# The first image's scores as a plain product, and an earlier load of X, in a single-core attention block

## The edit

The first image (b = 0) gets functions of its own, `first` on TensorE, ScalarE and VectorE, in place of `body(0, True)`. Its scores are the plain product: for each of eight row tiles, both halves of the keys against all four channel chunks, with no S and T sums and no partial results to add. Its row maximum is one reduction over both banks. The semaphores that the later images count on are raised by hand. In the set-up, X's load on the sync queue is issued before w_pt's, and VectorE takes X's moments, its statistics, the low parts of G, the normalised X and its low parts before the products with w_pt and the bias columns. Images 1 to 15 keep their code; the end of an image is moved into a function `finish`.

```diff
@@ -214,6 +217,20 @@
             at = (LEFT[name] * KH + kk) * GW + p % 2 * P
             return operand[:, p // 2, at:at + P]
 
+        def first_all(operand, chunk, half):
+
+            at = (KC * half + chunk) * GW
+            return operand[:, :, at:at + GW]
+
+        def first_tile(operand, chunk, n):
+            at = (KC * (n % 2) + chunk) * GW + n // 2 % 2 * P
+            return operand[:, n // 2 // 2, at:at + P]
+
+        def first_banks(n):
+
+            at = n // 2 % 2 * 4 + n % 2 * 2
+            return ps[:, at:at + 2, :].rearrange("p a i -> p (a i)")
+
         def right(xs, tvs, name, kk):
             if name in RIGHT:
                 return tvs[:, RIGHT[name] * KH + kk, :]
@@ -320,9 +334,9 @@
             sp.dma_start(vec[:], vecs).then_inc(s_vec, 16)
             for k in range(KC):
                 sp.dma_start(w_q[:, k, :], wq[k * P:(k + 1) * P, :]).then_inc(s_wq[k], 16)
-            sp.dma_start(w_pt[:], wpt.rearrange("(k p) c -> p k c", p=P)).then_inc(s_wpt, 16)
             for k in range(0, KC, 2):
                 sp.dma_start(x_in[:, k, :], image_rows(x, 0, k)).then_inc(s_x[k], 16)
+            sp.dma_start(w_pt[:], wpt.rearrange("(k p) c -> p k c", p=P)).then_inc(s_wpt, 16)
             body(0, True)
             with nc.sync.Fori(1, B - 1) as b:
                 body(b, True)
@@ -464,6 +473,43 @@
                             last.then_inc(s_o, 1)
                     if j < NT - 1:
                         last.then_inc(s_vfree, 1)
+
+            def first_u(half, chunk):
+                pe.wait_ge(s_wlo, KC * half + chunk + 1)
+                cols = slice(chunk * P, (chunk + 1) * P)
+                pix = slice(half * HN, (half + 1) * HN)
+                for k in range(KC):
+                    if half == 0 and chunk == 0:
+                        pe.wait_ge(s_xlo, k + 1)
+                    last = three(ps[:, KC * half + chunk, :], g_hi[:, k, cols], g_lo[:, k, cols], x_hi[:, k, pix],
+                                 x_lo[:, k, pix], k == 0, k == KC - 1)
+                last.then_inc(s_u0, 1)
+
+            def first_scores(n):
+                if n < 4:
+                    pe.wait_ge(s_u0lo, KC * (n % 2) + KC)
+                else:
+                    pe.wait_ge(s_exp, n - 3)
+                for half in range(2):
+                    keys = slice(half * HN, (half + 1) * HN)
+                    for c in range(KC):
+                        last = three(ps[:, n // 2 % 2 * 4 + n % 2 * 2 + half, :], first_tile(up_hi, c, n),
+                                     first_tile(up_lo, c, n), x_hi[:, c, keys], x_lo[:, c, keys], c == 0, c == KC - 1)
+                last.then_inc(s_e0, 1)
+
+            def first():
+                for half in range(2):
+                    for chunk in range(KC):
+                        first_u(half, chunk)
+                for n in range(NT):
+                    first_scores(n)
+                for j in range(NT):
+                    v_turn(0, j)
+                o_by_chunk(0, 0)
+                o_by_key(0, 1)
+                pe.sem_inc(s_u, 8)
+                for n in s_prod:
+                    pe.sem_inc(s_prod[n], PAIRS)
 
             def body(b, has_next):
                 for kk in range(KH):
@@ -513,7 +559,7 @@
                                             start=(k == 0), stop=(k == KC - 1))
                 last.then_inc(s_m, 1)
             pe.wait_ge(s_wlo, KC)
-            body(0, True)
+            first()
             with nc.tensor.Fori(1, B - 1) as b:
                 body(b, True)
             body(B - 1, False)
@@ -582,7 +628,10 @@
 
             def split_pt(b, n):
                 act.wait_ge(s_fetch, 16 * (NT * b + n + 1))
-                act.wait_ge(s_prod[4], PAIRS * b + 2 * (n // HT) + 2)
+                if at_start(b):
+                    act.wait_ge(s_e0, HT * (n // HT) + HT)
+                else:
+                    act.wait_ge(s_prod[4], PAIRS * b + 2 * (n // HT) + 2)
                 nc.scalar.activation(pt_tile(up_hi, n), fetched(n), ACT.Copy).then_inc(s_pthi, 1)
 
             def split_v(b, j):
...
+            def first():
+                for half in range(2):
+                    for chunk in range(KC):
+                        act.wait_ge(s_u0, KC * half + chunk + 1)
+                        nc.scalar.activation(first_all(up_hi, chunk, half), by_half(ps[:, KC * half + chunk, :]),
+                                             ACT.Identity, bias=u_bias[:, chunk:chunk + 1]).then_inc(s_u0hi, 1)
+                for n in range(4):
+                    exponent(0, n)
+                split_pt(0, 0)
+                split_pt(0, 1)
+                exponent(0, 4)
+                split_pt(0, 2)
+                exponent(0, 5)
+                split_pt(0, 3)
+                exponent(0, 6)
+                split_v(0, 0)
+                split_pt(0, 4)
+                exponent(0, 7)
+                split_v(0, 1)
+                split_v(0, 2)
+                split_pt(0, 5)
+                split_v(0, 3)
+                split_v(0, 4)
+                split_pt(0, 6)
+                split_v(0, 5)
+                split_v(0, 6)
+                split_v(0, 7)
+                split_pt(0, 7)
+                next_image(1)
 
@@ -658,13 +739,14 @@
                 split_x(0, k)
             for g in range(KC):
                 split_weight(m_hi, g, 1.0, s_m, 4)
-            for name in RIGHT:
-                for kk in range(KH):
-                    split_t(0, name, kk, first=True)
             act.wait_ge(s_bias, 2)
             act.wait_ge(s_bdot, 3 * KC)
-            act.wait_ge(s_tlo, 8)
-            body(0, True)
+            act.sem_inc(s_thi, 8)
+            act.sem_inc(s_w12, KH)
+            act.sem_inc(s_uhi, 14)
+            for copied in (s_s1, s_s12, s_s125):
+                act.sem_inc(copied, PAIRS)
+            first()
             with nc.scalar.Fori(1, B - 1) as b:
                 body(b, True)
             body(B - 1, False)
...
+            def first_u(half, chunk):
+                turn = KC * half + chunk
+                dve.wait_ge(s_u0hi, turn + 1)
+                nc.vector.scalar_tensor_tensor(out=first_all(up_lo, chunk, half), in0=by_half(ps[:, turn, :]),
+                                               scalar=u_bias[:, chunk:chunk + 1],
+                                               in1=first_all(up_hi, chunk, half).bitcast(F32), op0=ALU.add,
+                                               op1=ALU.subtract).then_inc(s_u0lo, 1)
+
+            def first_max(n):
+                dve.wait_ge(s_e0, n + 1)
+                nc.vector.tensor_reduce(row_max[:, n % 2:n % 2 + 1], first_banks(n), AX.X, ALU.max).then_inc(s_max0, 1)
+                dve.wait_ge(s_max0, n + 1)
+                shift(n)
+
+            def first():
+                dve.wait_ge(s_bias, 8)
+                for k in range(KC):
+                    add_kdot(0, k, x_in[:, 0, :])
+                for chunk in range(KC):
+                    first_u(0, chunk)
+                image_sums(0, x_in[:, 0, :])
+                for chunk in range(KC):
+                    first_u(1, chunk)
+                for n in range(NT):
+                    first_max(n)
+                    if n >= 1:
+                        transpose_blocks(0, n - 1)
+                    if n == 4:
+                        split_pt(0, 0)
+                    if n == 5:
+                        split_pt(0, 1)
+                        split_pt(0, 2)
+                    if n == 6:
+                        split_pt(0, 3)
+                    inverse(0, n)
+                split_v(0, 0)
+                transpose_blocks(0, 7)
+                split_v(0, 1)
+                split_pt(0, 4)
+                split_v(0, 2)
+                moments(1, 0)
+                split_v(0, 3)
+                split_pt(0, 5)
+                moments(1, 1)
+                split_v(0, 4)
+                split_v(0, 5)
+                split_pt(0, 6)
+                split_v(0, 6)
+                split_v(0, 7)
+                split_pt(0, 7)
+                moments(1, 2)
+                moments(1, 3)
+                group_stats(1)
+                finish(0, True)
+
@@ -996,6 +1133,17 @@
             for k in range(KC):
                 bias_product(0, w_k, s_wk[k], BQ, k, 2 * k - 1)
                 bias_product(1, w_q, s_wq[k], BK, k, 2 * k)
+            for k in range(KC):
+                moments(0, k)
+            dve.wait_ge(s_const, 5)
+            group_stats(0)
+            for g in range(2):
+                split_weight(g_hi, g_lo, g, SCALE, g, 0)
+            centre(0)
+            for g in range(2, KC):
+                split_weight(g_hi, g_lo, g, SCALE, g, 0)
+            for k in range(KC):
+                split_x(0, k)
             for k in range(KC):
                 bias_product(2, w_pt, s_wpt, BV, k, 2 * KC + k)
             dve.wait_ge(s_bdot, 3 * KC)
@@ -1015,26 +1163,15 @@
             dve.wait_ge(s_bias, 7)
```

(100 more changed lines are left out.)

## The computation

```python
xn = group_norm(x, gn_gamma, gn_beta)
q = conv1x1(xn, wq, bq).reshape(B, C, H * W)
k = conv1x1(xn, wk, bk).reshape(B, C, H * W)
v = conv1x1(xn, wv, bv).reshape(B, C, H * W)
scale = C ** (-0.5)
energy = jnp.einsum('bci,bcj->bij', q, k) * scale
attn = jax.nn.softmax(energy, axis=-1)
out = jnp.einsum('bij,bcj->bci', attn, v).reshape(B, C, H, W)
out = conv1x1(out, wp, bp)
return out + residual
```

## The kernel as it stood

| | before |
|---|---|
| time, median of 3 | 2074.81 us |
| profiled execution, time | 2075.33 us |
| its span | 2073.5 us |
| TensorE busy | 2048.0 us, 99% of the span |
| TensorE weight load busy | 1673.8 us, 81% |
| VectorE busy | 1573.8 us, 76% |
| ScalarE busy | 774.5 us, 37% |
| DMA, mean over the span | 116 GB/s |
| granted TensorE clock, mean | 0.997 |

### One profiled run, no edit

One profiled execution on the slowest core, in us unless ns is written; L12 is line 12 of the kernel. 1 busy time (PEld: TensorE's weight loads), 2 busy tenths in 40 slices (PEclk: granted clock), 3 DMA queues, 4 the chain that ended last, 5 costly groups with the idle time before them and its releaser, 6 DMA issues.

```text
span 2073.5 us, 26612 instructions
## 1 busy us (share of the span) xinstructions
PE 2048.0 (99%) x8906; PEld 1673.8 (81%) x8906; DVE 1573.8 (76%) x2790; ACT 774.5 (37%) x1161; POOL 20.3 (1%) x41
## 2 busy tenths in 40 slices
PE   8899999999999999999999999999999999999999
PEld 4778878888888888888888888888888888888887
DVE  7887786868869687786877868688796877968772
ACT  2433424334243343424434243342433434244340
POOL 0000000000000000000000000000000000000000
PEclk9999999999999999999999999999999999999999
DMA  3252433515334252332524335153341533325143
GB/s 122 87 166 73 139 105 103 155 66 169 115 91 132 70 177 99 112 110 92 176 76 135 105 105 157 66 164 120 88 134 66 174 106 111 111 92 177 36 133 112
DMA packets 173449, 239.99 MB, mean 116 GB/s; under 512 B 15664, under 2 KB 146736, under 8 KB 173360
## 3 DMA queue, kind: packets, MB, share of 16 engines
q1 hardware_dynamic: 171968, 236.00, 36.2%
q10 hardware_dynamic: 1392, 3.15, 0.4%
HBM read 138.42 MB, written 100.66 MB: 115 GB/s over the span
## 4 chain that ended last, share of the span: by engine, by line
PE 58%; DVE 17%; DMA 12%; SPq 5%; issue 3%; ACT 1%; DVEq 0%; ACTq 0%
PE ps L358 19%; PE ps L360 19%; PE ps L359 19%; DMA scratch<-blocks_out 12%; DVE blocks_out L856 7%; SPq L265 5%; DVE bn L678 3%; DVE tv_lo L867 2%; DVE up_lo L862 2%; DVE prob L849 1%; DVE ps L831 1%; DVE max_part L821 0%; ACT tv_hi L590 0%; DVE neg_shift L840 0%; DVE row_inv L847 0%
## 5 line engine op out<-in xcount | busy, mean ns | idle before, releaser
L358 PE MATMUL ps<-up_hi,tv_hi 128*128 128x512 f32 x1024 | 400.1, 391 | 7.2 <-DVE tv_lo L867 7.1
L359 PE MATMUL ps<-up_lo,tv_hi 128*128 128x512 f32 x1024 | 398.5, 389 | 0.0
L360 PE MATMUL ps<-up_hi,tv_lo 128*128 128x512 f32 x1024 | 398.5, 389 | 0.0
L358 PEld LDWEIGHTS ps<-up_hi,tv_hi 128*128 128x128 f32 x1024 | 192.2, 188 | 53.3 <-DVE tv_lo L867 13.6
L856 DVE STREAM_TRANSPOSE blocks_out<-prob 128x1024 f32<-128x1024 f32 x128 | 159.4, 1246 | 97.8 <-DMA scratch<-blocks_out 94.2
L360 PEld LDWEIGHTS ps<-up_hi,tv_lo 128*128 128x128 f32 x1024 | 192.2, 188 | 39.9
L359 PEld LDWEIGHTS ps<-up_lo,tv_hi 128*128 128x128 f32 x1024 | 192.2, 188 | 39.5
L586 ACT ACTIVATE up_hi<-blocks_in 128x1024 fp32r<-128x1024 f32 x128 | 135.5, 1059 | 219.6 <-DMA blocks_in<-scratch 219.5
L358 PE MATMUL ps<-x_hi,g_hi 128*128 128x512 f32 x512 | 200.0, 391 | 6.1 <-DVE x_lo L724 6.1
L358 PE MATMUL ps<-m_hi,x_hi 128*128 128x512 f32 x512 | 201.0, 393 | 0.8 <-ACT prob L579 0.6
L605 ACT ACTIVATE tv_hi<-x_in 128x512 fp32r<-128x512 f32 x120 | 75.3, 633 | 335.9 <-PE ps L360 200.6
(11 more groups left out here) (117 smaller groups left out, 3115.5 us busy)
## 6 DMA issues: line engine op xcount, KB each, us to landing
scratch<-blocks_out SPq DMA_DIRECT2D x512, 128.0 KB, 2.9
blocks_in<-scratch SPq DMA_DIRECT2D x128, 512.0 KB, 3.3
x_in<-x SPq DMA_DIRECT2D x62, 512.0 KB, 5.4
res<-x SPq DMA_DIRECT2D x64, 256.0 KB, 3.8
blocks_in<-x SPq DMA_DIRECT2D x64, 256.0 KB, 3.8
out<-res SPq DMA_DIRECT2D x64, 256.0 KB, 2.7
out<-blocks_in SPq DMA_DIRECT2D x64, 256.0 KB, 2.9
w_k<-wk ACTq DMA_DIRECT2D x4, 256.0 KB, 5.2
```

What stands on the lines that cost most here:

```text
L358: nc.tensor.matmul(acc, left_hi, right_hi, start=start, stop=False, skip_group_check=adds)
L359: nc.tensor.matmul(acc, left_hi, right_lo, start=False, stop=False, skip_group_check=adds)
L360: return nc.tensor.matmul(acc, left_lo, right_hi, start=False, stop=stop, skip_group_check=adds)
```

## A guess before measuring

TensorE, 99% busy, was taken to bound the kernel. Two waits and two clock losses less the added matmuls, 6.1 + 5.8 + 1.9 + 2.3 - 5.4 = 10.7 us, less about 0.5 us for w_pt, gave 2064.6 us (2062.0 to 2068.0).

## Measured

Run time went down by 0.64%.

The changed kernel takes 2062.05 us, the median of 6 runs (2059.47 to 2063.32), against 2074.98 us for the kernel before beside it (2074.01 to 2075.99): 12.93 us less. The ratio is 0.9936, with a 95% interval of 0.9923 to 0.9949. The profiled execution took 2060.21 us, with a span of 2058.4 us, 15.1 us less than before.

A forecast was written before the change was run, and what follows sets the result against it.

The forecast's parts named there:

- the two waits: First image, TensorE: 6.1 us idle before U for X's low part, 5.8 us after U for split sums; both vanish.
- U's earlier start: First image: U starts right behind M; the 6.1 us wait goes, less about 0.5 us for the later w_pt.
- the wait after U and the lower clock within U: First image, from U's start to the scores' start: the 5.8 us wait and 1.9 us of clock loss both go.
- what comes after the scores' start: First image's scores: 24 more matmuls cost 5.4 us on TensorE's path; 2.3 us of clock loss after the second wait goes.
- the lower clock after each wait: First image, TensorE: each idle stretch is followed by a lower granted clock, losing about 1.9 and 2.3 us.
- The way to end slower: First image's softmax chain lags on VectorE; TensorE stalls some 15 us before the output product: about 2080 us, slower chance 0.02.

The follow-up runs named there:

- the four of the second: The changed kernel run again, unchanged, beside the same runs of the kernel before as the two halves: 2059.94 us, ratio 0.9939.

## Afterwards

### Why the prediction was right in direction and too small

**The main cause.** Until about 84 us VectorE's queue, with ScalarE's copies between its steps, and not TensorE, set the pace of the first image in the kernel before. VectorE was busy for 54.73 of the 60 us between 25 and 85 us (the third busy time in this window of the kernel before):

```profile
25.00:85.00 60.00, 47.55 (x170) 34.49 (x170) 54.73 (x100) 23.32 (x36) 1.21 (x2) 0.89 0.06 20
```

TensorE waited 6.1 us for X's low part, 5.8 us for the sums of halves of U and 0.6 us behind the first addition of partial scores. The change takes that work out of TensorE's way from both ends: VectorE's work on X starts at 12.96 us in place of 25.06 us, and the sums of halves are not made. TensorE then has no wait from 20.13 us until the second image's U, which starts at 164.51 us in place of 178.65 us. With the plain scores alone the kernel gained 6.64 us (the wait before U stayed, the one after U went), with the new order of the set-up alone 4.62 us (U 6.25 us earlier, the wait after it grown from 5.8 to 9.6 us), with both, beside the same runs of the kernel before, 13.2 us.

**Right: the two waits.** The forecast was that the wait before U and the one after it both vanish. Both did. For U's earlier start it gave 5.6 us (a wait of 6.1 less 0.5 for the later arrival of w_pt), and U came 6.56 us earlier. That term was 1 us too small: w_pt's arrival held up M, the weight product ahead of U, by only 0.13 us, and the wait was counted from the end of M's row, though without a wait U starts before that end (at 33.54 us, with M's row from 20.13 us to 34.10 us). For the wait after U and the lower clock within U the forecast gave 5.8 + 1.9 = 7.7 us; the stretch from U's start to the scores' start shrank from 29.65 to 22.17 us, 7.48 us.

**Wrong: the size of what comes after the scores' start.** This is the step that failed. The forecast set 5.4 us for 24 more matmuls against 2.3 us of clock, a loss of 3.1 us. Measured from the scores' start to the second image's U there is no loss: 108.90 us before, 108.80 us after. The matmuls did cost their 5.4 us (0.227 us from start to start, 191 in a row), but in the kernel before TensorE had three more waits in this stretch, which the forecast put at nothing:

```profile
83.84 0.50 PE L358 MATMUL ps<-tv_hi,up_hi 128*128 128x512 f32 x1 [0.58 <-ACT s_buf L558]
...
108.80 0.50 PE L358 MATMUL ps<-m_hi,x_hi 128*128 128x512 f32 x1 [0.17 <-ACT prob L579]
...
139.07 0.50 PE L358 MATMUL ps<-up_hi,tv_hi 128*128 128x512 f32 x1 [1.41 <-DVE tv_lo L867]
```

They are 0.58 us for ScalarE's copy behind VectorE's first addition, 0.17 us for an exponent and 1.41 us for the low part of V. Taken from start to start, with the slower matmul behind each, they make 2.95 us, and none is left in the first image of the changed kernel. The sum stopped at the two waits that were large enough to see. The small ones hang on VectorE too: the copy had itself waited 3.37 us for VectorE's addition, the exponent 2.35 us for what VectorE makes of the row maximum, and the low part of V is VectorE's own work. That they vanished because VectorE had less to do is argued and not shown apart: TensorE's scores also became longer, which gives VectorE more time. By the second image's U the gain was 14.14 us where 10.2 us was forecast; of the 3.9 us between, 3.2 us lie here and 1.0 us in U's start, less 0.2 us between the two. This is what put the time, 2062.05 us, at the lowest end of the range (2062.0 to 2068.0 us; by the ratio of 0.9936, 2061.5 us of the 2074.81 us).

**Right only with the rest: the clock.** The forecast counted the lower clock after each wait, 1.9 and 2.3 us, as time that stands on the path. With filler matmuls, which feed nothing, in both waits of the old kernel the clock was 1.00 in U and 0.98 over the first scores and the wait behind them, and the kernel did not get faster (ratio 1.001, 1.0 to 1.0019): the scores started at 69.91 us against 69.75 us, and the wait behind the first addition grew from 0.58 to 2.77 us. In these traces the clock counted only where TensorE itself was the path, as with the plain scores alone, where U and its lower clock took 24.07 us against 22.17 us. The two clock terms belong in the sum of the whole change only because it removes VectorE's bound as well; the forecast did not see that condition.

**The way to end slower did not come up.** The fear was that VectorE does not keep up with the softmax of the plain scores. Its work on a tile fits into the tile's matmuls: VectorE waited 1.73 us for the second score tile. It came late only to the last two (to the last at 102.88 us, when TensorE had left the scores at 99.23 us), and TensorE waited for nothing of the first image's softmax.

**Not settled.** The six runs of the changed kernel beside the first comparison spread over 3.9 us, the four of the second over 1.0 us. The traces show the images after the first varying by up to 2.5 us between kernels that share their code, and no run here tells why. Nor does one tell where the microsecond goes between the 14.1 and 14.2 us gained by the second image's U in the two traces and the 12.9 and 13.2 us gained in the times.

### What to carry to other kernels

Where one engine idles a few microseconds on another's queue, list that queue from its start and see when it would be free. Bringing U forward alone, the first of two waits on the same crowded engine, moved part of the time into the second: of 6.25 us 4.6 us were kept. Taking work from the queue at both ends gave 13.2 us, where the two parts alone gave 6.6 and 4.6 us. A product with fewer matmuls that needs sums from another engine should be weighed against that engine's time: on the first image, where VectorE's sums held TensorE up, 24 more matmuls, 5.4 us, were repaid. The Trainium skill ("Perfetto Trace Analysis", Optimization Strategies) advises to work on the engines that block the critical path when the matmul engine waits for them; the traces here agree, as the 5.8 us between U's end and the scores' start went only when VectorE's sums did.

### What was not expected of the hardware

Raising the granted clock did not shorten the kernel but moved the fall of the clock. With matmuls that feed nothing put into the two waits of the kernel before, TensorE started its matmuls 0.227 us apart up to 80.74 us, idled for 2.77 us, and then started matmuls 0.43 us apart, its 1.2 GHz level, up to 86.62 us, where the kernel before, with 0.58 us of idling at the same place, went on at a granted clock of 1.00, its 2.4 GHz level. The idle stretches of 0.17 and 1.41 us in the kernel before were not followed by a lower clock either. The Trainium skill ("TensorE: Matmul & The Clock Gate", the section "Wait — 56ns, not 53.3ns?") gives 426.7 ns at the lower level and 215.7 ns at the higher one between starts of matmuls with 512 columns; the traces agree at the lower level (0.43 us), while here the higher one shows 0.227 us on fp32r operands, and the measurement decides.
